# A transformer block on eight cores: an opening with stacks copied part by part, factors spread in pieces, and weight and input loads moved

## The chip, the cores and the metric

The kernel runs on all 8 cores of one Trainium2 chip. The batch of 16 is split, two per core, and each core has all the weights; the cores don't talk to each other. The metric is the time of the slowest core in microseconds of device time, the median over the runs. The chip's engines are TensorE (PE), VectorE (DVE), ScalarE (ACT), GpSimd (POOL) and SyncE (SP), whose queue only issues DMAs here. Each engine works off its own queue in order, and waits on semaphores.

## The reference

For each batch of 1024 rows and width 256: layer norm, attention with 16 heads of 16, a residual, and a feed-forward part with weights rounded to -1, 0 and 1.

```python
def _quantize(W):
    gamma = jnp.mean(jnp.abs(W))
    return jnp.clip(jnp.round(W / (gamma + EPS)), -1.0, 1.0)

# attention, on layernorm(x)
qkv = x @ W_qkv + b_qkv
q, k, v = ...                       # 16 heads of 16
attn = jnp.einsum('bhqd,bhkd->bhqk', q, k) * scale
attn = jnp.where(causal, attn, -jnp.inf)
attn = jax.nn.softmax(attn, axis=-1)
out = jnp.einsum('bhqk,bhkd->bhqd', attn, v) @ W_out + b_out

# feed-forward
h = jax.nn.relu(x @ _quantize(W1).T + b1)
out = h @ _quantize(W2).T + b2

x = x + _layernorm(attention(_layernorm(x)))
x = x + _layernorm(ffn(_layernorm(x)))
```

## The kernel before

**Numbers in three parts.** Products of fp32 accuracy are made of several products of short numbers. Weights and activations are split in hi and lo. q and k are cut in three bf16 parts, HI, MID and LO: ACT writes HI from the bank with the bias added (L1154), DVE takes what is left (`rest`, L1283), ACT rounds it to MID (L1161), and DVE (in the opening) or POOL (in the trips) writes LO (`add_ql`, L838). Six pairs of parts (`PAIRS`) are then stacked on top of each other in the partition dimension, so that one matmul of 96 rows sums all six products: `stack_part` (L850) copies one of 12 parts (six of q into `qst`, six of k into `kst`, 64 KB each) by a DMA, and a 13th DMA writes zeros where the maxima will stand. Rows 96 to 127 of `qst` and `kst` hold factors that mask what lies above the diagonal. They are made by POOL (`make_factors`) and spread over all columns by four DVE copies (`("spread",)`, L1206), two for each of two slots, since groups of heads alternate between slots 0 and 1.

**Stages.** 16 heads are four groups of four; queries come in two chunks of 512. For a group and chunk the maxima products (`s`, L1458) go to a ring of four banks, DVE reduces each to row maxima (`pm`, L1223), splits these in three bf16 parts (`split`), PE transposes them (`nm`), DVE copies them out (`nmT`, L1250), and SP puts them into `qst` by a 12 KB DMA (`stack_max`, L932). Only then the exponent products (`st`, L1421, a ring of three banks) can start, with the maximum already subtracted; ACT takes the exponential (L1130), POOL masks the diagonal tile (L1057), and PE multiplies by v (`pv`, L1437). The order is `opening`, then the trip `first` (attention of batch 0 and preparation of batch 1), the trip `last` (attention of batch 1 and the rest of batch 0), then `closing`.

**What sets the order.** All engines walk the same list of items and do their share of each. For the opening this list is written out (`OPENING`, L333). For the trips `PLAN` gives slot numbers; a slot is one `st` item, and 192 slots make a trip. `("scores", 0, 1): (-4, 9, 8, 13)` says that the maxima products of group 0, chunk 1, are spread over slots -4 to 9, the split comes at slot 8 and the transpose at slot 13. 17 of these 27 products stand in the opening (`s0`). `("warm", n)` items are filler matmuls on PE (`WARM`, L100) whose result nobody reads. SP's queue has an order of its own, in `work` (L939): in the opening all weight loads, then the first stacks, 7 parts on SP and 5 on POOL's queue for chunk 0, 10 and 2 for chunk 1; then the maxima of chunk 0, the stacks of group 1, and so on. The stacks of chunk 1 are cut in two around the maxima's transfer where `before` is 6 and not 13. The mean of the second weight's absolute values is summed by ACT (`gsum`, L1106) and gives `gamma`, by which POOL quantises in pieces (`quant`). v is written by DVE with its bias (L1300) and copied to its layout by POOL (`vcopy`, L1085).

The functions that the change touches, with the lines of the profile:

Of the kernel before, what the change touches and what calls it, by code (L numbers as in the profile page):

```python
# [39 lines left out]
P = 128  # L40
# [39 lines left out]
HW_STACKS = 7  # L80
HW_STACKS_1 = 10
# [13 lines left out]

POOL_QL = ("first", "last")
# [3 lines left out]
WARM = (75, 30, 40, 36, 2)  # L100
# [11 lines left out]
        ("scores", 0, 1): (-4, 9, 8, 13),  # L112
# [8 lines left out]
        ("qk", 1): (10, 13, 26, 28),  # L121
# [9 lines left out]
        ("vcopy", -1): (-20,),  # L131
# [5 lines left out]
        ("quant", 0): (21, 33, 39, 49, 58, 63, 65, 71),  # L137
# [28 lines left out]
        ("qk", 1): (27, 30, 34, 37),  # L166
# [160 lines left out]
def unit_steps(units):  # L327
# [14 lines left out]
    ("warm", 3), ("split", 4, 0), ("nm", 4, 0), ("gsum", 0), ("gsum", 1), ("s0", 0), ("s0", 1), ("s0", 2), ("gsum", 2),  # L342
    ("s0", 3), ("v", 3), ("s0", 4), ("vcopy", 0), ("warm", 4), ("s0", 5), ("warm", 4), ("s0", 6), ("warm", 4), ("s0", 7),
    ("vcopy", 1), ("warm", 4), ("s0", 8), ("gamma",), ("warm", 4), ("s0", 9), ("vcopy", 2), ("warm", 4), ("s0", 10),
    ("warm", 4), ("s0", 11), ("warm", 4), ("s0", 12), ("warm", 4), ("s0", 13), ("warm", 4), ("s0", 14), ("warm", 4),
    ("s0", 15), ("warm", 4), ("s0", 16),
# [23 lines left out]
def transformer_block(nc, x, w_qkv, b_qkv, w_out, b_out, w1, b1, w2, b2, out):  # L370
# [36 lines left out]
    def counted(what, item, name):  # L407
# [8 lines left out]
        if what == "d_take":  # L416
            return item[1:] if kind == "lo" else item if kind in ("v", "s", "nm", "ot", "o", "gamma") else None
# [117 lines left out]
    with ctx:  # L535
# [94 lines left out]
        qk_loaded = sem("qk_loaded")  # L630
        qkv_loaded = sem("qkv_loaded")
        ffn_loaded = sem("ffn_loaded")
# [3 lines left out]
        factors_spread = sem("factors_spread")  # L636
# [25 lines left out]
        rden_done = sem("rden_done")  # L662
        v_copied = sem("v_copied")
# [31 lines left out]
        QK_LOADS, QKV_LOADS, FFN_LOADS = 16 * DK, 16 * (2 * DK + 7), 16 * 5  # L695
# [154 lines left out]
        def stack_part(eng, slot, c, n, done):  # L850

            if n == PARTS:
                eng.wait_ge(factors_spread, 4)
                eng.dma_start(qst[slot][ROW_MAX:ROWS, c, :, :], zeros).then_inc(done, 16)
                return
# [6 lines left out]
            eng.dma_start(dst, src[heads, term, cols]).then_inc(done, 16)  # L862

# [13 lines left out]
        def _(sp):  # L877
# [4 lines left out]

            def load_weights():
                for part in (1, 2):
                    load_qkv(part, qkv_loaded)
                load_bias(sp, 1, qkv_loaded)
                sp.dma_start(bv_row[:, :], b_qkv[2 * D:3 * D].partition_broadcast(P)).then_inc(qkv_loaded, 16)
                sp.dma_start(raw_o, w_out.rearrange("(k p) f -> p k f", p=P)).then_inc(qkv_loaded, 16)
                sp.dma_start(bo_row[:, :], b_out.partition_broadcast(P)).then_inc(qkv_loaded, 16)
                sp.dma_start(y[:, :, :], w1.rearrange("(t p) d -> p t d", p=P)).then_inc(ffn_loaded, 16)  # L890
                for k in range(DK):
                    sp.dma_start(raw_w2[k], w2[P * k:P * (k + 1), :]).then_inc(ffn_loaded, 16)
                sp.dma_start(b1_col[:, :], b1.rearrange("(c p) -> p c", p=P), allow_slow_non_contiguous=True).then_inc(ffn_loaded, 16)
                sp.dma_start(b2_row[:, :], b2.partition_broadcast(P)).then_inc(ffn_loaded, 16)
# [44 lines left out]
            def work(seg):  # L939
                has_a, has_b, has_c = seg.has_a, seg.has_b, seg.has_c  # L940
                if has_b:
                    if not has_c:
                        load_x(seg, range(CH))
                    for g in range(NG):
                        if g < NG - 1 or has_a:
                            before = STACKS // 2 if g == 1 else STACKS
                            stack(seg, g + 1, 1, 0, before)
# [6 lines left out]
                        if g < NG - 2 or has_a:  # L954
                            stack(seg, g + 2, 0, 0, STACKS)
                        if g == 1 and has_c:
                            load_residual(seg.ib)
                        if g >= 2 and has_c:
                            store(seg.ib - 1, g - 2)
                elif has_a:  # L960
# [3 lines left out]
                    load_weights()  # L964

                    stack(seg, NG, 0, 0, HW_STACKS)
# [635 lines left out]
```

## Time and profile before

| what | us |
| --- | --- |
| median of 3 runs | 423.79 (422.04 to 423.91) |
| the profiled execution: its time | 422.0 |
| the profiled execution: span of its slowest core (core 1) | 420.4 |
| spans of its other cores | 417.0 to 418.7 |
| PE busy in the span | 378.9 (90%) |
| DVE busy | 326.4 (78%) |
| ACT busy | 266.9 (63%) |
| POOL busy | 179.5 (43%) |

The profile follows one execution on its slowest core. Times in it are us from the span's start. "Busy" counts the instructions that compute; a wait and the issue of a DMA are not counted. Matmuls overlap, so a row of PE can be longer than its share of PE's stream. The time of the execution is 1.6 us longer than the span. The granted clock is TensorE's, 1.00 for its 2.4 GHz level and 0.50 for its 1.2 GHz level.

### The profile page before, as it was taken

How to read it: one execution, taken by the hardware profiler on the slowest of the kernel's cores; microseconds unless marked ns; L12 is line 12 of the kernel's file. 1: busy time of each engine (PE TensorE's matmuls, PEld its weight loads, DVE VectorE, ACT ScalarE, POOL GpSimd, SP SyncE). 2: the span in 40 equal slices, each digit the busy share in tenths (PEclk: the TensorE clock that was granted, in tenths of full speed). 3: DMA queues.
4: the chain of work that ended last, by engine and by line, in shares of the span. 5: the costliest groups of instructions: out<-in, count | busy, mean ns of one | idle time of the engine just before them, and what ended most of it. 6: DMA issues, size and time to landing. Idle time of an engine off the chain costs nothing.

```text
span 420.4 us, 10914 instructions; the slowest of 8 cores (417.0 to 420.4 us)
## 1 busy us (share of the span) xinstructions
PE 378.9 (90%) x2943; PEld 234.0 (56%) x2943; DVE 326.4 (78%) x705; ACT 266.9 (63%) x586; POOL 179.5 (43%) x274
## 2 busy tenths in 40 slices
PE   5687887999999999999998899999999998797991
PEld 5675634444346555543574455656667662286991
DVE  2869896899999868798878899898698755566763
ACT  0564056765976787686767786855665758648861
POOL 4791215286875724402215644114363335514242
PEclk9699999999999999999999999999999999998997
DMA  6754263022112003202320211023201000100011
GB/s 175 195 127 95 62 149 48 0 74 78 30 57 80 3 6 86 66 3 79 104 79 0 67 51 40 3 78 116 67 1 52 2 3 2 52 2 0 3 51 50
DMA packets 27826, 23.49 MB, mean 56 GB/s; under 512 B 6474, under 2 KB 27402, under 8 KB 27770
## 3 DMA queue, kind: packets, MB, share of 16 engines
q1 hardware_dynamic: 27418, 22.34, 19.6%
q0 software_dynamic: 352, 0.46, 0.5%
q8 instruction: 28, 0.46, 0.4%
q14 instruction: 28, 0.23, 0.2%
HBM read 7.74 MB, written 2.10 MB: 23 GB/s over the span
## 4 chain that ended last, share of the span: by engine, by line
PE 57%; SPq 11%; DVE 10%; issue 7%; POOL 5%; DMA 5%; ACT 3%; ACTq 0%; DVEq 0%; POOLq 0%
PE acc L1437 11%; PE ring_d L1458 11%; PE ring_a L1421 10%; SPq L862 10%; PE ring_a L1552 6%; PE facc L1570 5%; PE ring_d L1381 3%; PE ring_d L1514 3%; DVE pm L1223 2%; DVE stats L1345 2%; DMA qst<-nmT 2%; POOL rstd L1071 2%; PE facc L1458 2%; PE ring_d L1498 2%; DMA xin<-x 1%
## 5 line engine op out<-in xcount | busy, mean ns | idle before, releaser
L1130 ACT ACTIVATE probs<-ring_a 128x512 f32<-128x512 f32 (+3 forms) x384 | 167.6, 494 | 82.3 <-PE ring_a L1421 81.4
L1223 DVE TENSOR_REDUCE pm<-ring_d 128x1 f32<-128x512 f32 (+3 forms) x256 | 158.0, 655 | 21.1 <-PE ring_d L1458 20.1
L1421 PE MATMUL ring_a<-qst,kst 99*128 99x512 bf16 (+3 forms) x384 | 118.2, 327 | 7.5 <-ACT probs L1130 3.6
L1458 PE MATMUL ring_d<-kst,qst 96*128 96x512 bf16 (+4 forms) x484 | 92.1, 275 | 7.2 <-DVE pm L1223 2.5
L1057 POOL TENSOR_SCALAR_AFFINE_SELECT probs<-probs 128x512 f32<-128x512 f32 x64 | 42.4, 663 | 88.3 <-ACT probs L1130 85.0
L1437 PE MATMUL acc<-probs,v 128*17 128x512 f32 (+3 forms) x768 | 77.5, 490 | 0.1
L1458 PEld LDWEIGHTS ring_d<-kst,qst 96*128 96x128 bf16 (+1 forms) x484 | 37.1, 97 | 51.0 <-issue 39.2
L1421 PEld LDWEIGHTS ring_a<-qst,kst 99*128 99x128 bf16 x384 | 35.6, 97 | 47.7 <-issue 36.2
L1223 DVE TENSOR_REDUCE pm<-facc 128x1 f32<-128x512 f32 (+3 forms) x48 | 31.4, 654 | 2.5 <-PE facc L1458 2.3
L730 ACT ACTIVATE r<-ring_a,b_col 128x256 f32<-128x256 f32 x54 | 22.5, 468 | 16.0 <-PE ring_a L1552 15.6
L1068 POOL TENSOR_SCALAR var<-mv 128x2 f32<-128x2 f32 (+1 forms) x20 | 6.6, 332 | 60.3 <-DVE mv L1352 60.1
L752 DVE TENSOR_TENSOR h_lo<-r,h_hi 128x512 fp32r<-128x512 f32 x32 | 24.4, 764 | 5.9 <-ACT h_hi L744 5.7
L1437 PEld LDWEIGHTS acc<-probs,v 128*17 128x17 f32 x768 | 14.5, 96 | 21.7 <-issue 17.0
L1570 PE MATMUL facc<-w2T,h_lo 128*128 128x256 f32 x128 | 23.0, 302 | 1.3 <-DVE h_lo L752 1.0
L1570 PE MATMUL facc<-w2T,h_hi 128*128 128x256 f32 x128 | 22.9, 302 | 0.5 <-ACT h_hi L744 0.4
L1345 DVE BATCH_NORM_STATS2 stats<-y 128x6 f32<-128x256 f32 x48 | 17.9, 416 | 4.5 <-POOL y L765 3.0
L1400 PE MATMUL ring_a<-ident_bf 128*128 128x128 bf16 x205 | 18.8, 261 | 2.3 <-POOL ident_bf L992 2.3
L1071 POOL TENSOR_TENSOR rstd<-var,half_neg 128x2 f32<-128x2 f32 (+1 forms) x22 | 20.6, 936 | 0.0
L1570 PEld LDWEIGHTS facc<-w2T,h_lo 128*128 128x128 f32 x128 | 18.2, 191 | 3.6 <-issue 2.8
L1458 PE MATMUL facc<-kst,qst 96*128 96x128 bf16 (+4 forms) x92 | 17.9, 272 | 2.5 <-DMA qst<-qc 1.3
L1570 PEld LDWEIGHTS facc<-w2T,h_hi 128*128 128x128 f32 x128 | 18.3, 194 | 2.7 <-issue 1.8
L742 POOL CAST h_hi<-r 128x512 fp32r<-128x512 f32 x16 | 10.6, 662 | 20.9 <-ACT r L730 13.7
(176 smaller groups left out, 604.9 us busy)
## 6 DMA issues: line engine op xcount, KB each, us to landing
qst<-qc SPq DMA_DIRECT2D x93, 64.0 KB, 3.1
kst<-kc SPq DMA_DIRECT2D x92, 64.0 KB, 3.0
xin<-x SPq DMA_DIRECT2D x4, 512.0 KB, 6.3
xin<-x SPq DMA_DIRECT2D x2, 1024.0 KB, 5.6
out<-y SPq DMA_DIRECT2D x3, 512.0 KB, 3.6
y<-L_ffn_W SPq DMA_DIRECT2D x1, 1024.0 KB, 10.2
vst<-L_attn_W_qkv SPq DMA_DIRECT2D x6, 128.0 KB, 5.5
hat_y<-L_ffn_W SPq DMA_DIRECT2D x1, 512.0 KB, 11.5
```

The costliest lines, as they stand in the source:

```text
L752: ops.tensor_tensor(h_lo[:, u % HB, :, :], r[:, u % RB, :, :], h_hi[:, u % HB, :, :].bitcast(F32), ALU.subtract).then_inc(h_lo_done, 1)
L862: eng.dma_start(dst, src[heads, term, cols]).then_inc(done, 16)
L1057: nc.gpsimd.affine_select(out=diag, in_=diag, compare_op=ALU.is_ge, fill=0.0, base=0, pattern=[[0, GROUP], [1, P]], channel_multiplier=-1) ...
L1071: nc.gpsimd.tensor_tensor(rstd[:, e, 0:t], var[:, e, 0:t], half_neg[:, 0:t], ALU.pow).then_inc(ln_sems["rstd"][k], 1)
L1130: nc.scalar.activation(probs[seg.buffer(g, s) % PT][:, j, columns(s, off)], bank[:, off:BANK], ACT.Exp, scale=SCALE).then_inc(a_taken, 1)
L1223: nc.vector.tensor_reduce(pm[:, k0 // BANK, i, js[0]:js[-1] + 1], bank[:, 0:w * len(js)].rearrange("p (j w) -> p j w", w=w), AX_X, ALU.max ...
L1345: op = nc.vector.bn_stats(stats[:, e, i, :], src[:, t0 + i, :])
L1421: nc.tensor.matmul(bank[:, off:BANK], kst[g % 2][0:ROWS, j, P * kt:P * (kt + 1)], qst[g % 2][0:ROWS, c, j, off:BANK], start=True, stop=Tru ...
L1437: mm = nc.tensor.matmul(acc[QUAD * j:QUAD * j + HD + 1, off:BANK], v[:, kt, GROUP * (g % NG) + j, 0:HD + 1], probs[seg.buffer(g, s) % PT][ ...
L1458: mm = nc.tensor.matmul(bank[:, n * w + x0:n * w + x1], qst[g % 2][0:rows, i // CT, j, P * (i % CT):P * (i % CT + 1)], kst[g % 2][0:rows, ...
L1552: mm = nc.tensor.matmul(bank[:, QT * i:QT * (i + 1)], w1T[:, k, P * f:P * (f + 1)], a[:, k, cols], start=(n == 0 and k == 0), stop=(n == 1 ...
L1570: mm = nc.tensor.matmul(facc[:, D * t:D * (t + 1)], h[:, u % HB, i, P * t:P * (t + 1)], w2T[:, f, :], start=(f == 0 and not low and t == 0 ...
```

## The change

**Opening.** The list is written anew. `spread` is cut in pieces, one per slot, chunk and tile; those of slot 0 stay on DVE, between the steps that make q and k, and those of slot 1 go to ACT, two of them into slots 6 and 9 of the trip. The statistics of the second half of x stand behind the first `xT_lo`. The numbers of fillers change (75, 30, 40, 36 and twelve times 2 become 112, 8, 96, 12, 16 and 24). The four `v` items are spread between maxima products, are taken by ACT without the bias, and POOL adds the bias when it copies. Only 6 of the 27 maxima products of group 0, chunk 1, stay in the opening; the other 21 go to slots 0 to 13. ACT begins with a dummy exponential.

**First stacks.** `first_stacks` copies a part as soon as the term it needs is there (HI, MID or LO) and shares the 12 parts of each chunk by two lists: 8 on SP, 4 on POOL. The 13th is not written there, before or now.

**Loads and sums.** The qkv weights of v are loaded ahead of those of the second half of q and k, and each group of loads has a semaphore of its own. w1 is loaded between the first stacks of the two chunks; the two halves of w2 with b1 and b2 behind the transfer of the first maxima. `gsum` 0 to 3 and `gamma` move from the opening to slots 2, 12, 18, 21 and 24, and the first `quant` piece from 21 to 26. Three of four `vcopy` items of batch 0 move to slots 16, 30 and 50. x of batch 1 is loaded behind the stacks of group 2, chunk 0, where it stood ahead of the stacks of group 1, chunk 1. The stacks of chunk 1 are cut in two in every group but one.

```diff
-HW_STACKS = 7
-HW_STACKS_1 = 10
+SYNC_STACKS = (((2, 0), (4, 0), (5, 0), (0, 1), (3, 1), (4, 1), (0, 0), (2, 1)),) * 2
+POOL_STACKS = (((3, 0), (1, 0), (5, 1), (1, 1)),) * 2
...
+WHOLE_STACKS = (("first", 2),)
...
-WARM = (75, 30, 40, 36, 2)
+WARM = (112, 8, 96, 12, 24, 16)
...
-        ("scores", 0, 1): (-4, 9, 8, 13),
+        ("scores", 0, 1): (0, 13, 13, 14),
...
+        ("spread", 1, 1): (6, 9),
...
+        def first_stacks(eng, seg, c, stacks, done):
+
+            waited = set()
+            for n, w in stacks:
+                term = PAIRS[n][w]
+                if (term, w) not in waited:
+                    if term == HI:
+                        eng.wait_ge(hi_done, seg.done("hi", "qk", 0, c, w))
+                    elif term == MID:
+                        eng.wait_ge(qm_done, seg.done("ql", "ql", 0, c, w))
+                    else:
+                        eng.wait_ge(ql_done, seg.done("ql", "ql", 0, c, w))
+                    eng.nop(nofuse=True)
+                    waited.add((term, w))
+                stack_part(eng, 0, c, 2 * n + w, done)
+
+        def spread(slot, c, w):
+
+            src = (query_factors, key_factors)[w]
+            if w == 0:
+                dst = qst[slot][ROW_MAX:P, c, :, :].rearrange("p j (n f) -> p (j n) f", f=P)
+                return [(dst, src.unsqueeze(1).to_broadcast([P - ROW_MAX, dst.shape[1], P]))]
+            dst = kst[slot][ROW_MAX:P, :, BANK * c:BANK * (c + 1)].rearrange("p j (n f) -> p j n f", f=P)
+            src = src.unsqueeze(1).unsqueeze(1).to_broadcast([P - ROW_MAX, GROUP, CT, P])
+            return [(dst, src)]
...
-                    if not has_c:
-                        load_x(seg, range(CH))
                     for g in range(NG):
                         if g < NG - 1 or has_a:
-                            before = STACKS // 2 if g == 1 else STACKS
+                            before = STACKS if (seg.name, g) in WHOLE_STACKS else STACKS // 2
                             stack(seg, g + 1, 1, 0, before)
...
                         if g < NG - 2 or has_a:
                             stack(seg, g + 2, 0, 0, STACKS)
+                        if g == 0 and not has_c:
+                            load_x(seg, range(CH))
...
-                    stack(seg, NG, 0, 0, HW_STACKS)
-                    stack(seg, NG, 1, 0, HW_STACKS_1)
+                    load_qkv(2, v_loaded)
+                    load_qkv(1, qkv_loaded)
...
+                    first_stacks(sp, seg, 0, SYNC_STACKS[0], first_stacked[0])
+
+                    sp.wait_ge(pool_stacked[0], 16 * len(POOL_STACKS[0]))
+                    sp.dma_start(y[:, :, :], w1.rearrange("(t p) d -> p t d", p=P)).then_inc(ffn_loaded[0], 16)
+                    first_stacks(sp, seg, 1, SYNC_STACKS[1], first_stacked[1])
                     stack_max(seg, NG, 0)
+                    sp.dma_start(raw_w2[0], w2[0:P, :]).then_inc(ffn_loaded[1], 16)
+                    sp.dma_start(b1_col[:, :], b1.rearrange("(c p) -> p c", p=P), allow_slow_non_contiguous=True).then_inc(ffn_loaded[1], 16)
+                    sp.dma_start(raw_w2[1], w2[P:2 * P, :]).then_inc(ffn_loaded[2], 16)
+                    sp.dma_start(b2_row[:, :], b2.partition_broadcast(P)).then_inc(ffn_loaded[2], 16)
...
+                        if seg.name == "opening" or (seg.name == "first" and g < 0):
+
+                            bias = bv_row[:, HD * h:HD * (h + GROUP)].rearrange("p (j d) -> p j d", d=HD).unsqueeze(1).to_broadcast([P, TT, GROUP, HD])
+                            op = nc.gpsimd.tensor_tensor(dst, src, bias, ALU.add)
...
+            act.wait_ge(const_pool, 4)
+            nc.scalar.activation(gpart[:, 0:1], neg_round[:, 0:1], ACT.Exp)
...
-                            hw = (HW_STACKS, HW_STACKS_1)[i // CT]
-                            need(pe, first_stacked[i // CT], 16 * hw)
-                            need(pe, pool_stacked[i // CT], 16 * (PARTS - hw))
+                            pe.wait_ge(factors_spread[0], 2 * (i // CT + 1))
+                            pe.wait_ge(first_stacked[i // CT], 16 * len(SYNC_STACKS[i // CT]))
+                            pe.wait_ge(pool_stacked[i // CT], 16 * len(POOL_STACKS[i // CT]))
```

DVE in the opening, from the first use of the factors to the first row maxima; before, behind `xT_lo` of the first half of x:

```order
L1206 COPY kst<-factors 32x4096 x2
L1206 COPY qst<-oT 32x4096 x2
L1283 SCALAR_TENSOR_TENSOR rest<-ring_d,bqk_col,qc 128x512
L1283 SCALAR_TENSOR_TENSOR rest<-facc,bqk_col,kc 128x512
L838 TENSOR_TENSOR qc<-rest,qc 128x512
L838 TENSOR_TENSOR kc<-rest,kc 128x512
L1274 TENSOR_TENSOR xT_lo<-ring_d,xT_hi 128x512 x2
L1283 SCALAR_TENSOR_TENSOR rest<-ring_d,bqk_col,qc 128x512
L1283 SCALAR_TENSOR_TENSOR rest<-facc,bqk_col,kc 128x512
```

and now, behind the second half's statistics:

```order
L1416 TENSOR_SCALAR var<-mv 128x4
L1269 COPY kst<-factors 32x4x512
L1347 SCALAR_TENSOR_TENSOR rest<-ring_d,bqk_col,qc 128x512
L1269 COPY qst<-oT 32x2048
L1347 SCALAR_TENSOR_TENSOR rest<-facc,bqk_col,kc 128x512
L853 TENSOR_TENSOR qc<-rest,qc 128x512
L853 TENSOR_TENSOR kc<-rest,kc 128x512
L1338 TENSOR_TENSOR xT_lo<-ring_d,xT_hi 128x512 x2
L1269 COPY kst<-factors 32x4x512
L1269 COPY qst<-oT 32x2048
L1287 TENSOR_REDUCE pm<-facc 128x4
L1287 TENSOR_REDUCE pm<-ring_d 128x2
```

The four long copies of one block have become four short ones, each in front of what the next step needs, and the first reduces stand right behind the last of them.

SP at the end of the first loads; before:

```order
L890 DMA y<-L_ffn_W 128x8x256
L892 DMA hat_y<-L_ffn_W 128x1024
L892 DMA r<-L_ffn_W 128x1024
L893 DMA b_col<-L_ffn_b 128x8x1
L894 DMA b_row<-L_ffn_b 128x256
L847 NO_OP
L862 DMA qst<-qc 16x4x512 [waits ql_done]
L862 DMA kst<-kc 16x4x512
```

and now:

```order
L997 DMA bv_row<-L_attn_b_qkv 128x256
L891 NO_OP [waits hi_done]
L877 DMA qst<-qc 16x4x512 x3
L891 NO_OP [waits hi_done]
L877 DMA kst<-kc 16x4x512 x3
L891 NO_OP [waits ql_done]
L877 DMA qst<-qc 16x4x512
L891 NO_OP [waits ql_done]
L877 DMA kst<-kc 16x4x512
L1001 DMA y<-L_ffn_W 128x8x256 [waits pool_stacked0]
L891 NO_OP [waits hi_done]
L877 DMA qst<-qc 16x4x512 x3
```

The loads of w1, w2, b1 and b2 stood ahead of the first stack and are behind it, and a stack part now waits for its own term (`hi_done`, `ql_done`) and not all for the last LO.

PE in the maxima products of group 0, chunk 1; before:

```order
L1458 MATMUL ring_d0<-kst0,qst0 128x128 x4
L1400 MATMUL ring_a0<-ident_bf 128x128 x2
L1458 MATMUL ring_d1<-kst0,qst0 128x512
L1400 MATMUL ring_a0<-ident_bf 128x128 x2
L1458 MATMUL ring_d2<-kst0,qst0 128x512
L1400 MATMUL ring_a0<-ident_bf 128x128 x2
L1458 MATMUL facc<-kst0,qst0 128x512
L1400 MATMUL ring_a0<-ident_bf 128x128 x2
L1458 MATMUL ring_d0<-kst0,qst0 128x512
L1404 MATMUL ring_d1<-gsum,aT_lo 128x2
L1400 MATMUL ring_a0<-ident_bf 128x128 x2
L1458 MATMUL ring_d2<-kst0,qst0 128x128 x4
```

and now, at the same product:

```order
L1521 MATMUL ring_d1<-kst0,qst0 128x512
L1483 MATMUL ring_a0<-qst0,kst0 128x512
L1521 MATMUL ring_d2<-kst0,qst0 128x512
L1521 MATMUL facc<-kst0,qst0 128x512
L1483 MATMUL ring_a1<-qst0,kst0 128x512
L1521 MATMUL ring_d0<-kst0,qst0 128x512
L1521 MATMUL ring_d1<-kst0,qst0 128x128 x4
L1483 MATMUL ring_a2<-qst0,kst0 128x512
L1521 MATMUL ring_d2<-kst0,qst0 128x128 x4
L1483 MATMUL ring_a0<-qst0,kst0 128x512
L1521 MATMUL facc<-kst0,qst0 128x512
L1521 MATMUL ring_d0<-kst0,qst0 128x512
```

The pairs of fillers between the maxima products (`kst0,qst0`) are gone, and exponent products (`qst0,kst0`) stand among them.

## Rows read from the trace of the kernel before

**Rows 1.** Stretches: us, then busy time of PE, PEld, DVE, ACT, POOL; PEclk, DMA share, GB/s.

```profile
40.00:68.50 28.50, 24.27 (x175) 14.38 (x175) 23.51 (x51) 7.68 (x19) 5.98 (x9) 0.94 0.48 100
68.50:100.00 31.50, 30.46 (x233) 14.45 (x234) 27.83 (x57) 22.73 (x51) 18.87 (x20) 1.00 0.13 36
```

**Rows 2.** Chain that ended last, 0 to 80 us: start us, us, what.

```profile
30.55 4.83 DMA qst<-qc
...
64.94 3.39 DMA qst<-nmT
```

**Rows 3.** ACT in order of time: start us, us, line, op, out<-in, count.

```profile
10.64 1.28 ACT L826 ACT_TABLE_LOAD   x1 [10.64 <-POOL shift L1074]
11.94 2.07 ACT L826 ACTIVATE hat_x<-xin,shift,rstd 128x256 f32<-128x256 f32 x4
...
32.36 1.90 ACT L1106 ACTIVATE att<-y 128x2048 f32<-128x2048 f32 x1
```

**Rows 4.** DVE in order of time, opening and start of the first trip.

```profile
17.62 2.36 DVE L1206 COPY kst<-factors 32x4096 bf16<-32x4096 bf16 x2
19.90 2.77 DVE L1206 COPY qst<-oT 32x4096 bf16<-32x4096 bf16 x2
23.30 0.75 DVE L1283 SCALAR_TENSOR_TENSOR rest<-ring_d,bqk_col,qc 128x512 f32<-128x512 f32 x1 [0.63 <-ACT qc L1154]
...
25.65 1.00 DVE L838 TENSOR_TENSOR kc<-rest,kc 128x512 bf16<-128x512 f32 x1
...
33.69 1.87 DVE L1300 TENSOR_TENSOR vst<-ring_d,bv_row 128x512 f32<-128x512 f32 x3
36.11 0.69 DVE L1223 TENSOR_REDUCE pm<-facc 128x4 f32<-128x512 f32 x1 [0.55 <-PE facc L1458]
...
63.57 0.22 DVE L1250 COPY nmT<-ring_d 48x128 bf16<-48x128 bf16 x1
```

**Rows 5.** PE in order of time, three of its filler groups.

```profile
2.31 6.05 PE L1400 MATMUL ring_a<-ident_bf 128*128 128x128 bf16 x75 [2.31 <-POOL ident_bf L992]
...
15.89 3.41 PE L1400 MATMUL ring_a<-ident_bf 128*128 128x128 bf16 x30
...
23.26 2.40 PE L1400 MATMUL ring_a<-ident_bf 128*128 128x128 bf16 x40
```

**Rows 6.** Stretches of 1 us, same columns as rows 1.

```profile
13.00:14.00 1.00, 0.00 (x0) 0.00 (x0) 1.00 (x4) 1.00 (x3) 0.62 (x3) 0.50 0.87 166
...
40.00:41.00 1.00, 1.00 (x8) 0.83 (x9) 1.00 (x3) 0.00 (x0) 0.00 (x0) 0.52 0.45 129
```

**Rows 7.** POOL in order of time, the v copy and a two-input operation.

```profile
48.23 2.28 POOL L1085 COPY v<-vst 128x512 f32<-128x512 f32 x4 [12.88 <-DVE vst L1300]
...
64.42 1.16 POOL L838 TENSOR_TENSOR qc<-rest,qc 128x512 bf16<-128x512 f32 x1 [0.65 <-ACT qc L1161]
```

**Rows 8.** SP's queue in order of time, issues of DMAs.

```profile
13.33 2.38 SPq L893 DMA_DIRECT2D b_col<-L_ffn_b  x1
15.76 4.50 SPq L894 DMA_DIRECT2D b_row<-L_ffn_b  x1
...
45.52 0.61 SPq L862 DMA_DIRECT2D qst<-qc  x1
...
93.95 0.76 SPq L854 DMA_DIRECT2D qst<-factors  x1
```

**Rows 9.** DVE in order of time, first read of the next batch's x.

```profile
101.31 0.74 DVE L1345 BATCH_NORM_STATS2 stats<-xin 128x6 f32<-128x256 f32 x2
```

**Rows 10.** DMA issues: count, KB each, median us from issue to landing.

```profile
qst<-qc SPq DMA_DIRECT2D x93, 64.0 KB, 3.1
...
xin<-x SPq DMA_DIRECT2D x4, 512.0 KB, 6.3
```

**Rows 11.** PE in order of time, first exponent products of chunk 1, groups 0 and 3.

```profile
68.46 0.38 PE L1421 MATMUL ring_a<-qst,kst 99*128 99x512 bf16 x1 [2.00 <-DMA qst<-nmT]
...
177.59 0.38 PE L1421 MATMUL ring_a<-qst,kst 99*128 99x512 bf16 x1 [0.77 <-DMA qst<-nmT]
```

More of the change, by code:

```diff
@@ L130 @@
         ("v", 3): (145,),
-        ("vcopy", -1): (-20,),
+        ("spread", 1, 1): (6, 9),
+        ("gsum", 0): (2,),
+        ("gsum", 1): (12,),
+        ("gsum", 2): (18,),
+        ("gsum", 3): (21,),
+        ("gamma",): (24,),
+        ("vcopy", -3): (16,),
+        ("vcopy", -2): (30,),
+        ("vcopy", -1): (50,),
         ("vcopy", 0): (150,),
@@ L416, in counted @@
         if what == "d_take":
+            if kind == "v" and name == "opening":
+                return None
             return item[1:] if kind == "lo" else item if kind in ("v", "s", "nm", "ot", "o", "gamma") else None
@@ L1099, in work @@
                     kind, *key = item
-                    if kind == "gsum":
+                    if kind == "spread" and key[0] == 1:
+                        act.wait_ge(factors_made, N_FACTORS)
+                        for dst, src in spread(*key):
+                            op = nc.scalar.activation(dst, src, ACT.Copy)
+                        op.then_inc(factors_spread[1], 1)
+                    elif kind == "v" and seg.name == "opening":
+                        u, = key
+                        if u == 0:
+                            for part in range(3):
+                                act.wait_ge(wqkv_split[part], WQKV_SPLIT[part])
+                        elif u == TT // 2 - 1:
+                            act.wait_ge(wo_split, 2)
+                        act.wait_ge(d_full, seg.done("d", *item))
+                        nc.scalar.activation(vst[:, 2 * u:2 * u + 2, :], ring_d[seg.place("d", item, DR[seg.name])][:, :].rearrange("p (t d) -> p t d", t=2),
+                                             ACT.Copy).then_inc(v_taken, 1)
+                    elif kind == "gsum" and key[0] <= DK:
                         i, = key
-                        act.wait_ge(ffn_loaded, FFN_LOADS)
+                        act.wait_ge(ffn_loaded[i], FFN_LOADS[i])
                         need(act, gamma_step, i)
@@ L1198, in work @@
                         split_qkv(dve, nc.vector, 0)
-                    elif kind == "spread":
+                    elif kind == "spread" and key[0] == 0:
                         dve.wait_ge(factors_made, N_FACTORS)
-                        for tiles, src in ((kst, key_factors), (qst, query_factors)):
-                            for tile in tiles:
-                                dst = tile[ROW_MAX:P].rearrange("p a b -> p (a b)") if tiles is kst else tile[ROW_MAX:P].rearrange("p c a b -> p (c a b)")
-                                dst = dst.rearrange("p (n f) -> p n f", f=P)
-                                nc.vector.tensor_copy(dst, src.unsqueeze(1).to_broadcast([P - ROW_MAX, dst.shape[1], P])).then_inc(factors_spread, 1)
-                    elif kind == "gsum" and key[0] == DK:
+                        for dst, src in spread(*key):
+                            op = nc.vector.tensor_copy(dst, src)
+                        op.then_inc(factors_spread[0], 1)
+                    elif kind == "gsum" and key[0] > DK:
                         dve.wait_ge(gamma_step, 1 + DK)
@@ L1287, in work @@
                         add_ql(dve, nc.vector, seg, item)
[L1288 removed]
+                    elif kind == "v" and seg.name != "opening":
                         u, = key
[L1291 to L1297 removed]
+                        if u == 0:
                             need(dve, v_copied, seg.ia * NG)
@@ L1371, in wait_d_free @@
                 last = seg.last_user("d", item, DR[seg.name])
-                if last:
+                if last and last[0].name == "opening" and last[1][0] == "v":
+                    pe.wait_ge(v_taken, last[1][1] + 1)
+                elif last:
                     pe.wait_ge(d_taken, last[0].done("d_take", *last[1]))
```

72 lines of the change are left out of this document (30 added, 42 removed), and 16 rows, old and new, of the table OPENING.

## The prediction, made before the changed kernel ran

> **What bounds the kernel now.** I read the table of stretches first. From 68.5 us on, PE is busy 30.46 of 31.50 us at full granted clock, and its rows there leave hardly a gap: behind that point the kernel costs what PE has to stream. Between 40 and 68.5 us DVE is busy 23.51 of 28.50 and ACT only 7.68 [rows 1]. So the change can gain only in the first 68 us, and what it gains there lasts to the end if PE's stream behind it stays the same. Next I read the chain of waits: the row maxima begin when the last piece of the first stacks lands (30.55 + 4.83 = 35.38), and a 12 KB transfer of the maxima, issued at 64.94, lands 3.39 later [rows 2]; my marker, the first exponent product of the second chunk of group 0 (PE, 68.46), waits 2.00 for it [rows 11]. Before 35 us the chain is a pipeline of small steps over all engines, so I read each engine's rows in order of time [rows 3 to 7]. Last, the queue on SP [rows 8].
>
> **Up to the first row maxima.** The activation table is loaded when ACT first has data: 1.28 us at 10.64, then four normalisations of 2.07 in all [rows 3]. The dummy exponential loads it while ACT has nothing to do, so hat_x ends at 14.01 - 1.28 = 12.7.
> The Trainium skill (ScalarE: Activation LUTs, What ACT_TABLE_LOAD costs) counts a drain to each load, about 2.66 us in all; the row shows the normalisation starting right at the load's end, 1.30 us behind its start, and by the page's figure the gain would be 1.4 us larger.
> Fillers on PE: 30 took 3.41 us at half clock [rows 5, 6], starting 1.9 us behind hat_x. Now eight (0.9 at half clock, 0.45 at full) start at 14.6, so the first q and k products start at about 15.2 in place of 19.3.
> On DVE four spread copies stand in a block, 2.36 for two of kst and 2.77 for two of qst, from 17.62 to 22.67, ahead of the first rest at 23.30 [rows 4]. Now half a slot's k part (2.36/4 = 0.59) and q part (0.69) go between the two rests (0.75 each), and the other x half's statistics stand ahead of them, ending at about 17.9, shortly behind the factors (ready by 17.62). 17.9 + 0.59 + 0.69 + 1.50 = 20.7, and two LO parts (up to 1.00 each, kc from 25.65) give about 22.4, where they ended at 26.65: 4.2 us.
> Stacks: before, every part waited for the last LO. Now six of SP's eight need only HI, POOL's four need MID, and one issue (0.61, [rows 8]) is left behind the last LO. 23.0 + a landing of 3.1 (median) to 4.83 [rows 2, 10] = 26.1 to 27.8. On POOL the second shift comes first, then four issues: about 26 too, an estimate.
> The second x half pays: ACT normalises it behind the MID copies, from about 21.3, an estimate (23.4 at its end). 96 fillers stand ahead of its transposes: at 2.40 per 40 they take 5.8 us, at 3.41 per 30 they take 10.9 [rows 5]. At full clock they end at about 23.4, with the normalisation; DVE does two xT_lo and two spread halves (1.28) and is free at about 27.3. First reduce: 27.3 in place of 36.11 [rows 4], **8.8 us**.
>
> **From there to the marker.** DVE is nearly always busy, so I count its work. From 36.11 to the second nmT at 63.57 are 27.5 us. Added: two rests and two LO parts of the second half, 0.75 x 2 + about 1.4 = 2.9. Removed: the fourth v (1.87/3 = 0.6), gsum and gamma (0.4), one rest now behind nmT (0.7): 1.7. So 27.3 + 27.5 + 1.2 = 56.0: **7.6 us** are left. Beneath it must fit: PE (11 maxima products move out of the opening into slots 0 to 13, which DVE paces), and ACT, which takes over four v copies, four spread halves and one gsum. The nearest row for a half spread on ACT is 2048 elements in 1.90 us [rows 3]; DVE does it in 0.6 to 0.7.
> The Trainium skill (ScalarE: Activation LUTs, the same section) gives one element per cycle and lane for bf16 as for fp32, an estimate of 1.99 us for 2048: by it the two halves in slots 6 and 9 would cost 0.2 more.
> ACT's idle time [rows 1] holds v and two halves; the other two halves and the gsum inside slots 2 to 12 (5.7) meet 16 exponentials in about 13 us: just full. I charge 0.5.
> SP: the second weight's loads now stand behind the first nmT (at about 38.5 instead of 44.60): four issues. b1's took 2.38, b2's 4.50 while the queue was backed up [rows 8]; less is queued now, so I take 0.6 for it and about 1.2 for each half of w2: 5.4. Then 12 stack issues from about 44 (0.61 to 0.62 each, [rows 8]), zeros, and six more: 57.3. nmT, ready at 56.2, goes at once where it waited behind the whole stack before (63.57 + 0.22 to 64.94). Landing 3.0, near the stacks' median of 3.1 and the 3.39 of this transfer before [rows 2, 10]: marker at **60.3** in place of 68.46, **8.1 us**; with ACT's 0.5, 7.6.
>
> **Behind the marker, on PE's path.** The third gsum (1024 elements, about 1.06) falls at slot 18 where ACT and PE go step by step: -0.8 (0 to -1.1). v copies with bias on POOL: the plain copy took 2.28 for four [rows 7]; a two-input operation of 512 elements took 1.16 there, so three copies in the trip add about 3.5 us to POOL, hidden but where masks are dense: -0.3 (0 to -1.5).
> The Trainium skill (GPSIMD Engine Reference, 4.1 Engine selection) speaks against it: two-input elementwise work is about twice as slow there as on VectorE; by it a copy with addition takes twice the plain one, an estimate of 1.2, as the row says.
> x's load leaves its place ahead of stack (1, 1) on SP and goes behind the zeros of stack (2, 0), issued at 93.95 [rows 8]; two issues push stack (2, 1) by 1.0, which lands as PE wants it: -0.8 (0 to -1). Its data are read by the statistics at 101.31 [rows 9], 6.4 us behind; loads land after 6.3 (median, [rows 10]): a tie. Splitting the stacks of group 3 lets the maxima's transfer pass seven issues: +0.7 of the 0.77 that PE waited [rows 11]; elsewhere nmT's early place only removes idle time of DVE.
> Sum: 8.1 - 0.5 - 0.8 - 0.3 - 0.8 + 0.7 = 6.4, and I take 6.6, since the slowest core's transfers (4.83, 3.39) may fall nearer the median. The profiled execution took 422.0 us (span 420.4); the median is 423.8, 1.8 above. **423.8 - 6.6 = 417.2.** With every price at its bad end (the sum at 3) 421, at its good end (10) 414.
>
> **Rivals.**
> (a) SP becomes the bound. If b2's broadcast stalls again (4.50) or b1's tiny packets hold the queue, 4 us come back at the marker: 421. For it: it stalled once; against, by the sizes in the code: 2 MB were then queued ahead, now 1 MB.
> (b) The clock falls at the first gap. Before, PE paused from 8.4 until hat_x ended at 14.01 and was granted 0.50 from 13 us [rows 5, 6]. 112 fillers end near 10.4, so a pause of 2.4 stays; the pause of 2.00 ahead of 68.46 left the clock whole [rows 1, 11]. If it falls, products and part of the 96 fillers run at half speed and the second x half comes 2.3 later: 419.5.
> (c) Nothing reaches the marker: a landing or POOL's weight splits (now behind its stacks) hold the second chunk's maxima until 45 us and not 38.5, which gives 6 of the 6.6 back: 423.
> (d) Slower: the change removes the 24 fillers between the maxima products. Before, PE was granted 0.52 at 40 us, behind a stretch in which it waited for DVE between such products [rows 6]. In 38 to 56 us PE's own work, by estimate, is some 15 us at full clock and 30 at half, against DVE's 27 maxima of about 0.6. If the clock is low for three quarters of that stretch, PE sets the pace and loses some 9 us: 426. It decides once more than half of the stretch is granted 0.5. Against: 40 to 68.5 was granted 0.94 [rows 1], and the products of v and exponents now lie in the same stretch.
>
> **How the numbers follow.** Forecast 0.60, (a) 0.12, (b) 0.12, (c) 0.07, (d) 0.07, other 0.02. 0.5% is 2.1 us, about what can be told from no change, so faster means below 421.7: the forecast, (b) and most of (a), 0.81; same: (c) and the rest of (a), 0.12; slower: (d), 0.07. Range 413.0 to 422.5: the forecast's bounds with (a) and (b).
>
> **What will show it.** No table load behind the first shift; first reduce at 26 to 29 us; a second nmT issue at 56 to 59 with its data just ready; the marker near 60; granted clock 1.0 from 10 to 60; PE from the marker to the end as long as before (352 us) within 2. Wrong if the fillers end behind the second x half, if ACT's exponentials hold PE in slots 6 to 20, if v's copies delay masks, or if DVE waits for x.

## The result, and the profile after

| | before | changed |
| --- | --- | --- |
| median | 423.05 us (422.04 to 423.91, 5 runs) | 426.59 us (426.29 to 428.3, 5 runs) |
| span of the slowest core in the profiled run | 420.4 us | 424.8 us |
| spans of the other cores | 417.0 to 418.7 us | 419.0 to 424.5 us |

The ratio is 1.0103, with a 95% interval of 1.0073 to 1.0132: the change is **slower by 1.0%**. The forecast was 417.2 us with a range of 413.0 to 422.5. Some executions of these kernels take 1.5% or more above their fastest, mostly with a low granted clock on one die's cores; they are left out of every ratio, median and average over runs below.

The page of the changed kernel, first lines:

```profile
span 424.8 us, 11072 instructions; the slowest of 8 cores (419.0 to 424.8 us)
PE 381.1 (90%) x3006; PEld 235.7 (55%) x3006; DVE 321.7 (76%) x701; ACT 277.2 (65%) x595; POOL 180.4 (42%) x275
```

ACT has 10 us more to do and DVE 5 less, as the change says. Sums over the span do not say where 4 us went; the stretches do. Stretches of the slowest core (columns as in rows 1):

```profile
40.00:68.50 28.50, 24.47 (x166) 13.30 (x165) 24.12 (x48) 21.46 (x38) 7.30 (x8) 0.94 0.48 100
68.50:100.00 31.50, 27.99 (x212) 12.55 (x210) 27.82 (x59) 19.17 (x45) 22.05 (x24) 1.00 0.31 76
100.00:130.00 30.00, 28.16 (x187) 12.91 (x187) 23.30 (x58) 22.41 (x49) 19.94 (x25) 0.89 0.17 51
```

Against [rows 1], PE is busy 27.99 of 31.50 us behind 68.5 where it was busy 30.46, the DMA engines' share there is 0.31 and not 0.13, and the granted clock falls in the stretch behind it. So PE's stream has new gaps behind 68.5 us, where the prediction took it as fixed.

**The opening did what was forecast.** Rows of ACT, DVE and PE of the changed kernel (start, us, engine and line; in brackets the idle time ahead and what ended it):

```profile
9.78 2.07 ACT L841 ACTIVATE hat_x<-xin,shift,rstd 128x256 f32<-128x256 f32 x4 [6.73 <-POOL shift L1111]
20.67 0.69 DVE L853 TENSOR_TENSOR kc<-rest,kc 128x512 bf16<-128x512 f32 x1 [0.23 <-ACT kc L1227]
16.82 5.53 PE L1462 MATMUL ring_a<-ident_bf 128*128 128x128 bf16 x96
27.13 0.69 DVE L1287 TENSOR_REDUCE pm<-facc 128x4 f32<-128x512 f32 x1
58.62 0.22 DVE L1314 COPY nmT<-ring_d 48x128 bf16<-48x128 bf16 x1 [0.61 <-PE ring_d L1529]
61.33 0.38 PE L1483 MATMUL ring_a<-qst,kst 99*128 99x512 bf16 x1
```

No table load stands ahead of hat_x. The 96 fillers run at full clock, and the first reduce is at 27.13 (36.11 in [rows 4]). The second nmT comes at 58.62 and the marker at 61.33, 7.1 us ahead of [rows 11].

**Where it went.** The trace has 384 exponentials on ACT, one per slot and 192 per trip. The start of each is a milestone, the same in all kernels here, so I took the time between such milestones on each core and the mean over the eight cores of the profiled run. These numbers are worked out from the starts of the `probs` rows on ACT:

```
stretch (slots)    before  changed  difference
start to 0          54.12    44.82     -9.30
0 to 16 (marker)    13.49    17.28     +3.79
16 to 32            13.69    15.91     +2.22
32 to 48             9.65     9.67     +0.03
48 to 64            10.68    13.85     +3.17
64 to 80            11.88    12.82     +0.94
80 to 128           38.83    38.83      0.00
128 to 160          24.16    23.51     -0.65
160 to 192          21.42    22.44     +1.02
192 to 224          31.63    29.80     -1.83
224 to 256          27.42    30.35     +2.93
256 to 352          88.99    89.28     +0.28
352 to the end      72.14    73.52     +1.38
span (mean)        418.10   422.09     +3.99
```

5.5 us are won up to the marker, 4.1 are lost between slots 48 and 80, 2.2 between 16 and 32 and 2.9 between 224 and 256; the other rows, gains and losses, sum to 0.2. The first loss, as PE, SP and the chain show it on core 4:

```profile
91.26 0.94 SPq L929 DMA_DIRECT2D xin<-x  x2
96.24 0.77 SPq L960 DMA_DIRECT2D qst<-nmT  x1
```

```profile
92.80 0.62 PE L1521 MATMUL ring_d<-kst,qst 128*128 128x128 bf16 x8 [1.45 <-DMA qst<-factors]
101.52 1.01 PE L1483 MATMUL ring_a<-qst,kst 99*128 99x512 bf16 x2 [3.14 <-DMA qst<-nmT]
249.92 0.38 PE L1521 MATMUL ring_d<-kst,qst 128*128 128x128 bf16 x4 [2.62 <-DMA qst<-factors]
```

```profile
96.24 5.14 DMA qst<-nmT
```

x is issued at 91.26, and the 12 KB with the maxima follow at 96.24. They take 5.14 us to land. On cores 0 to 7 this transfer took 2.33, 5.72, 3.92, 3.61, 5.14, 2.70, 3.61 and 5.72 us; in the kernel before, where no load stood just ahead of it, it took 2.20 to 2.28 us on all eight. (The 3.39 of [rows 2] belongs to the transfer at the marker, and to the core where that one was slowest.) PE stands still for 3.14, and at the end of this wait the granted clock falls. Core 4 and core 5 (0.21 us of the same wait), us 102 to 106 and 106 to 110:

```profile
core 4: us, PE busy (x) PEld busy (x) DVE busy (x) ACT busy (x) POOL busy (x), PEclk, DMA share, GB/s
102.00:106.00 4.00, 4.00 (x12) 1.52 (x10) 1.77 (x8) 3.18 (x7) 3.57 (x6) 0.50 0.09 26
106.00:110.00 4.00, 3.85 (x28) 1.52 (x28) 1.36 (x4) 3.20 (x7) 2.21 (x3) 0.76 0.00 0
```

```profile
core 5: us, PE busy (x) PEld busy (x) DVE busy (x) ACT busy (x) POOL busy (x), PEclk, DMA share, GB/s
102.00:106.00 4.00, 3.44 (x28) 1.39 (x29) 3.09 (x15) 4.00 (x9) 2.88 (x6) 1.00 0.10 26
106.00:110.00 4.00, 4.00 (x28) 1.35 (x31) 3.74 (x13) 3.17 (x7) 3.57 (x5) 1.00 0.01 3
```

The two cores are not at the same products in these stretches, so the counts (x12 and x28) can't be compared. The same piece of work can: the 16 products of the probabilities with v that come next take 1.48 us on core 4 and 0.84 on core 5.

```profile
106.14 1.48 PE L1499 MATMUL acc<-probs,v 128*17 128x256 f32 x16
103.30 0.84 PE L1499 MATMUL acc<-probs,v 128*17 128x256 f32 x16
```

The wait for the maxima was 3.93, 3.14 and 4.02 us on cores 1, 4 and 7, and these are the three slowest cores of the run (423.5, 424.8, 424.5). On cores 0 (none) and 5 (0.21) it hardly exists, and these are the two fastest (419.7, 419.0), although the clock fell on them too, and on core 2: it was 0.50 from 93 to 96 us, behind the earlier wait for the zeros.

### The profile page after: what moved, and what is told of

It reads as the page before. It is cut to its first block, busy times and chain, and to the rows that moved or that the text cites. A ratio compares the mean times of both kernels' runs of the same rounds, so it can differ in the third digit from the quotient of the medians.

```text
span 424.8 us, 11072 instructions; the slowest of 8 cores (419.0 to 424.8 us)
## 1 busy us (share of the span) xinstructions
PE 381.1 (90%) x3006; PEld 235.7 (55%) x3006; DVE 321.7 (76%) x701; ACT 277.2 (65%) x595; POOL 180.4 (42%) x275
## 4 chain that ended last, share of the span: by engine, by line
PE 58%; DVE 10%; SPq 9%; issue 7%; ACT 5%; POOL 5%; DMA 4%; ACTq 0%; DVEq 0%; POOLq 0%
PE acc L1499 12%; PE ring_a L1483 11%; PE ring_d L1521 11%; SPq L877 8%; PE ring_a L1615 5%; PE ring_d L1443 5%; PE facc L1633 4%; PE ring_d L1577 3%; DVE pm L1287 2%; DVE stats L1405 2%; PE facc L1521 2%; POOL rstd L1108 2%; DMA qst<-factors 2%; PE ring_d L1561 2%; PE ring_d L1536 1%
## 5 line engine op out<-in xcount | busy, mean ns | idle before, releaser
L1483 PE MATMUL ring_a<-qst,kst 99*128 99x512 bf16 (+3 forms) x384 | 121.5, 335 | 8.1 <-ACT probs L1196 4.2
L1499 PE MATMUL acc<-probs,v 128*17 128x512 f32 (+3 forms) x768 | 78.5, 497 | 0.2
L743 ACT ACTIVATE r<-ring_a,b_col 128x256 f32<-128x256 f32 x54 | 22.5, 467 | 17.1 <-PE ring_a L1615 16.7
L1405 DVE BATCH_NORM_STATS2 stats<-y 128x6 f32<-128x256 f32 x48 | 17.9, 416 | 4.8 <-POOL y L778 3.3
L1633 PEld LDWEIGHTS facc<-w2T,h_lo 128*128 128x128 f32 x128 | 17.9, 189 | 4.3 <-issue 3.7
L1462 PE MATMUL ring_a<-ident_bf 128*128 128x128 bf16 x268 | 17.5, 229 | 2.3 <-POOL ident_bf L1031 2.3
```

Source lines behind the costliest of these rows:

```text
L743: op = nc.scalar.activation(dst, src, ACT.Relu, bias=bias)
L1405: op = nc.vector.bn_stats(stats[:, e, i, :], src[:, t0 + i, :])
L1483: nc.tensor.matmul(bank[:, off:BANK], kst[g % 2][0:ROWS, j, P * kt:P * (kt + 1)], qst[g % 2][0:ROWS, c, j, off:BANK], start=True, stop=Tru ...
L1499: mm = nc.tensor.matmul(acc[QUAD * j:QUAD * j + HD + 1, off:BANK], v[:, kt, GROUP * (g % NG) + j, 0:HD + 1], probs[seg.buffer(g, s) % PT][ ...
L1633: mm = nc.tensor.matmul(facc[:, D * t:D * (t + 1)], h[:, u % HB, i, P * t:P * (t + 1)], w2T[:, f, :], start=(f == 0 and not low and t == 0 ...
```

## The experiments

No run undid a single piece of the opening, the sums' slots or the split of the stacks; what is said of those rests on rows alone. The four runs share one set of runs of the kernel before, whose median there was 422.13 us. The changed kernel was timed apart from them (1.0103), so the kernels are compared by their ratios to before. The spans of all cores are known for each run. Their averages tell two things apart that the metric mixes, how long a core takes and how far the slowest lies above the others:

| kernel (runs) | mean of the eight cores, us | slowest core, us |
| --- | --- | --- |
| before (26) | 418.4 | 420.7 |
| changed (5) | 421.8 | 425.0 |
| x's load early again (11) | 419.0 | 421.9 |
| old q and k slots in the second trip (6) | 420.2 | 423.5 |
| both undone (11) | 418.2 | 421.3 |
| x's load in the queue's gap (9) | 417.2 | 419.1 |

### x's load early again

```diff
                 if has_b:
+                    if not has_c:
+                        load_x(seg, range(CH))
                     for g in range(NG):
...
-                        if g == 0 and not has_c:
-                            load_x(seg, range(CH))
```

> The changed kernel with one part undone: the load of the next batch's x stands again ahead of the stacks of group 1, chunk 1. Theory A (the x load is the thief): behind it stands the 12 KB transfer of the maxima (issued 96.24), which PE waits up to 4.0 us for at 101.5, and on five cores the granted clock then falls or the reduces start late. Then this wait is under 0.5 us on all cores, and the time is about 423.5 (3 us under the changed kernel's 426.6). Theory B (the loss near 100 us is the queue of stack issues itself, x or not): the wait on the maxima's transfer stays above 1 us and the time is within 1 us of 426.6. If the x load pushes stack (1, 1) instead, the maxima products of group 1, chunk 1 start later by its two issues and the gain is smaller, 424.5.

Measured: 423.07 us, ratio 1.0050 (1.0018 to 1.0082), so about half of the loss is gone (1.03% to 0.50%, 2.2 us). No core waits for the maxima near 100 us any more, and slots 48 to 64 take 10.87 in place of 13.85 (before: 10.68). The transfer of the maxima lands in 2.21 to 2.38 us on all eight cores, in place of 2.33 to 5.72. Theory A holds; B would have kept the wait. What B named is there too, only smaller. PE of core 5:

```profile
92.26 0.61 PE L1521 MATMUL ring_d<-kst,qst 128*128 128x128 bf16 x8 [1.33 <-DMA qst<-factors]
102.83 0.38 PE L1521 MATMUL ring_d<-kst,qst 96*128 96x512 bf16 x1 [0.38 <-DMA qst<-factors]
243.32 0.38 PE L1521 MATMUL ring_d<-kst,qst 128*128 128x128 bf16 x4 [1.40 <-DMA qst<-factors]
```

All eight cores wait 0.71 to 1.33 us for the zeros of stack (2, 0) near 93 us, and 1.40 to 2.80 for those near 245. On the slowest core, the wait near 104 is 1.42, the clock falls, and slots 64 to 80 take 15.9 where the others take 11.9 to 12.5.

### Old q and k slots in the second trip

```diff
-        ("qk", 1): (27, 33, 36, 37),
+        ("qk", 1): (27, 30, 34, 37),
```

> The changed kernel with one part undone: in the second trip the q and k products of the second column half are at slots 27, 30, 34, 37 again and not 27, 33, 36, 37. Theory C (these slots set when the stack of group 2, chunk 0, can be issued): its first issue, 22.0 us behind the maxima's copy of group 1, chunk 0, in the changed kernel and 17.9 before, goes back to 18; PE's wait of 1.4 to 2.6 us for the zeros of that stack near 250 us goes to under 0.5, the fall of the granted clock behind it on four cores goes too, and the time is 1.5 to 3 us lower than the changed kernel's, about 424.5. Rival: the wait comes from crowded transfers, so it stays, and the time is within 0.5 us of 426.6.

Measured: 424.95 us, ratio 1.0091 (1.0060 to 1.0123). By time this is not told apart from the changed kernel's 1.0103. By stretches it is plain: slots 224 to 256 take 27.47 (27.41 to 27.51 on all cores) in place of 30.35 (28.90 to 32.46), no core waits for those zeros, and the clock no longer falls there. But slots 192 to 224 take 31.21 in place of 29.80. So the new slots win 1.4 us there and give 2.9 back: net 1.5 lost, at the low end of what theory C gave, since it had not seen the gain. By the ratios the gain is 0.5 us, outside the 1.5 to 3 that was expected; that the stretches are right rests on all eight cores of one execution each, and on the mean of the cores over the runs (420.2 against 421.8). The x load's loss is untouched; PE of core 0:

```profile
100.96 0.78 PE L1483 MATMUL ring_a<-qst,kst 99*128 99x512 bf16 x2 [2.49 <-DMA qst<-nmT]
```

### Both undone

The edits of the two kernels above together.

> Both parts undone (x load early, old slots of the second trip). If A and C both hold and add up: about 421, under both kernels, with the opening's gain at the marker (first exponent product of group 0, chunk 1, near 61) kept up to the end but for some 2 us that PE loses between 61 and 77 us. If the gain of the opening is lost by something else (a clock that falls in any case, ACT's sums in slots 2 to 18), 423 or more.

Measured: 422.13 us, ratio 1.0030 (0.9991 to 1.0069): no difference to before can be told. The ratio puts it at 423.4, so by time the expected 421 was missed, and the other outcome that it names (423 or more) came. The two gains do add on the mean of the cores, which is 418.2 against 418.4 before; what is left is the distance of the slowest core, 3.1 us above that mean against 2.3. Its runs scatter from 420.2 to 426.1, with the median core always at 416.8 to 419.0 and the slowest at up to 424.3. The profiled execution is the fastest of them (420.21), so what the slow core loses in the runs of 424 to 426 is not seen. Waits for the zeros are there even so. PE of core 2, the slowest:

```profile
93.36 0.62 PE L1521 MATMUL ring_d<-kst,qst 128*128 128x128 bf16 x8 [1.12 <-DMA qst<-factors]
104.34 0.38 PE L1521 MATMUL ring_d<-kst,qst 96*128 96x512 bf16 x1 [0.83 <-DMA qst<-factors]
```

Two cores also wait for the second maxima again at the marker, 0.93 us on core 1 and 0.61 on core 5, since the x load now lies some 7 us ahead of that transfer, with stack parts between them; it took 3.31 and 2.99 us to land there, and 2.2 to 2.4 on the other six cores:

```profile
63.14 0.38 PE L1483 MATMUL ring_a<-qst,kst 99*128 99x512 bf16 x1 [0.93 <-DMA qst<-nmT]
```

### x's load in the queue's gap

```diff
                             if g == 0 and has_c:
                                 load_residual(seg.ib - 1)
+                            if g == 0 and not has_c:
+                                load_x(seg, range(CH))
                             stack_max(seg, g + 1, 0)
...
-                        if g == 0 and not has_c:
-                            load_x(seg, range(CH))
```

with the old q and k slots of the second trip.

> Old slots in the second trip, and the x load in SP's idle stretch: behind the last zeros of stack (1, 1) (64.3 us) and ahead of the maxima of group 1, chunk 0 (80.5), where 16 us pass with nothing issued. Theory A expects x landed by about 72 us, in nobody's way: no wait for a maxima transfer near 100 us, and a time 0 to 1 us below the kernel with x early, about 420.5. If it is the number of bytes in flight anywhere that matters, not their place, it is no better than the kernel with x early.

Measured: 420.97 us, ratio **0.9974 (0.9952 to 0.9996)**, the best of the kernels here: 1.1 us under the kernel before and 1.3% under the changed one. It differs from the kernel with the old slots (1.0091) in the place of x's load alone, and that is worth 1.2%, about 4.9 us. SP of its slowest core shows where the load stands:

```profile
64.62 0.75 SPq L869 DMA_DIRECT2D qst<-factors  x1
65.47 0.94 SPq L929 DMA_DIRECT2D xin<-x  x2
81.57 0.77 SPq L960 DMA_DIRECT2D qst<-nmT  x1
```

15 us without another issue lie behind it, and no core waits more than 0.14 us for a maxima transfer anywhere between 60 and 112 us. Slots 48 to 64 take 11.3 us here and 11.2 with x early and the old slots, so in that stretch the gap is no better than the early place; what it adds is at the marker, where nobody waits now, and in the distance of the slowest core (1.9 us above the mean, the least of all). Against the kernel with both undone the ratio is 0.6% lower, but its runs overlap with that one's better half, so the size of this step stays uncertain; the intervals, 0.9991 to 1.0069 and 0.9952 to 0.9996, overlap by a hair. The waits for the zeros are still there, on core 1 for instance:

```profile
93.28 0.62 PE L1521 MATMUL ring_d<-kst,qst 128*128 128x128 bf16 x8 [1.51 <-DMA qst<-factors]
104.04 0.38 PE L1521 MATMUL ring_d<-kst,qst 96*128 96x512 bf16 x1 [0.61 <-DMA qst<-factors]
```

## Why the prediction was wrong

**The bound.** "From 68.5 us on PE's stream bounds" was true of the kernel before only, and there with nothing to spare. The clearest sign is the first maxima product of group 2, whose zeros three cores waited for before, by 0.17 to 0.22 us, and all wait for now (0.80 to 1.49). SP's queue bounds there: on core 4 it issues from 80.54 to 92.20 us without a pause of over 0.2. SP of core 4, changed and before:

```profile
80.54 0.75 SPq L960 DMA_DIRECT2D qst<-nmT  x1
86.03 1.74 SPq L877 DMA_DIRECT2D kst<-kc  x1
90.41 0.75 SPq L869 DMA_DIRECT2D qst<-factors  x1
```

```profile
83.38 0.70 SPq L932 DMA_DIRECT2D qst<-nmT  x1
92.00 0.76 SPq L854 DMA_DIRECT2D qst<-factors  x1
```

Behind the maxima's transfer stand 12 parts and then the zeros. PE wants the zeros 10.7 to 10.9 us behind the issue of the maxima, on all cores and in both kernels, and they land 2.3 to 2.5 us behind their own issue. So PE does not come earlier against the queue than it did: both moved up together. What changed is that the zeros are issued 9.14 to 9.90 us behind the maxima, where it was 8.47 to 8.62, and nearly all of it is one issue of a 64 KB part that takes 1.05 to 1.82 us; before, none in this series took over 0.61. Each of the four kernels of the experiments has such an issue there too, on every core (0.91 to 1.87), and PE waits the longer the longer it is. The kernel before also has issues of this length (1.50 at 96.12 on core 4), but behind these zeros, where nobody waited. What puts it into the series now is not known, and no run tried it.

That the marker's gain "lasts to the end if PE's stream stays the same" was the assumption that failed: of 5.5 us at the marker on the mean of the cores, the kernel with x in the gap still holds 2.4 at slot 352, and the changed kernel is 2.6 late there. From the marker to the end it takes 363.5 us on core 4, where the prediction had 352 within 2.

**Opening, step by step.** Right: hat_x ended at 11.9 (forecast 12.7); second LO at 21.4 (22.4); fillers at full clock, ended at 22.4 (23.4); first reduce 27.13 (27.3). The clock kept 1.00 from 10 to 48 us on this core. Rival (b) did come on one core of eight: core 7 was granted 0.50 from 13 to 14 us, behind a wait of 2.05 for hat_x, and its first exponential came at 45.5 where the mean is 44.8. Core 1, with the clock whole, was as late (45.6), so at most 0.7 us can be put down to the clock, and not the 2.3 that (b) charged. Rival (d) falls too: 0.74 and 0.83 in 48 to 56 us is far from half of 38 to 56 us at the low level, and core 5, without that dip, passed the marker within 0.2 us of core 4. Rival (c) falls, since the marker came at 61.33.

**To the marker: 2.6 us short in the second nmT**, 58.62 against 56.0. I had counted DVE's work as nearly all that passes there. DVE in fact idles between the steps, 0.64 us for PE at 29.84, 0.60 at 36.32, 0.59 and 0.71 at 41.55 and 44.15, and some more, since the maxima products alternate with v and q/k products in the new order. In exchange SP was not the bound: the second weight's two halves, b1 and b2 took 1.95 us of SP, not 5.4.

```profile
40.31 0.38 SPq L1004 DMA_DIRECT2D hat_y<-L_ffn_W  x1
40.74 0.42 SPq L1005 DMA_DIRECT2D b_col<-L_ffn_b  x1
41.21 0.58 SPq L1006 DMA_DIRECT2D r<-L_ffn_W  x1
41.83 0.43 SPq L1007 DMA_DIRECT2D b_row<-L_ffn_b  x1
```

So rival (a), as I placed it, was wrong, and its first words (SP becomes the bound) were right at another place, some 30 us later. The 57.3 that I gave for the end of SP's issues was also more than its own terms add up to: 44, 18 issues of 0.62 and one of 0.76 make 55.9. The transfer of the second maxima went out 0.1 us behind its data and landed in 2.27 us, not 3.0. So three errors nearly cancel, 2.6 us late in the data, 1.0 early in the queue and 0.7 early in the landing: the marker came at 61.33, forecast 60.3.

**The gain at the marker was read off one core.** 8.1 us was the difference to the 68.46 of core 1. Over the eight cores the marker's exponential stood at 67.6 before, and at 62.1 now: 5.5. PE of core 4 in the kernel before:

```profile
66.35 0.38 PE L1421 MATMUL ring_a<-qst,kst 99*128 99x512 bf16 x1 [1.58 <-DMA qst<-nmT]
```

Core 1 was the slowest in good part because of its opening: 1.3 of the 2.3 us that it ended above the mean of the cores stood at the marker. Much of what a faster opening wins on such a core is won only until the next-slowest one sets the time.

**x's load, costed at -0.8, cost about 3.** This is the step that failed most. I costed the two issues (1.0 us of SP) and the readers of x (a tie at 101.31), but not what the load does to the next small transfer on the same queue, the maxima of group 1, chunk 1, issued 5 us behind it. On core 4 these were ready 0.5 us ahead of their issue, and the rest of the 3.14 that PE waited is the longer landing (5.14 against 2.3). Undoing it alone gave 3.0 us in slots 48 to 64 (2.2 us of the time). The statistics never waited for x; that part was right.

**The q and k slots of the second trip, costed at nothing.** The line ("qk", 1): (27, 33, 36, 37) stood in the change, and the prediction passed over it, nor does the diff of the first part show it. In the second trip it moves the first issue of the stack of group 2, chunk 0, from 17.9 to 22.0 us behind the maxima's copy of group 1, chunk 0, so its last issue is late by 3.3 us on the mean and PE waits 1.38 to 2.62 us for the zeros; on several cores the clock falls there too (0.57 in 245 to 250 us on core 6). Net 1.5 us.

**gsum, -0.8 (0 to -1.1).** The stretch from slot 16 to 32 lost 2.2. PE's rows show 1.26 us of wait for `rest` of k, then 0.75 for the exponentials behind the third sum, which took 1.14 with its read:

```profile
63.41 0.33 PE L1521 MATMUL ring_d<-kst,qst 96*128 96x256 bf16 x2 [1.26 <-DVE rest L1347]
66.32 0.38 PE L1483 MATMUL ring_a<-qst,kst 99*128 99x512 bf16 x1 [0.75 <-ACT probs L1196]
```

```profile
64.55 1.05 ACT L1172 ACTIVATE att<-r 128x1024 f32<-128x1024 f32 x1
65.50 0.19 ACT L1172 ACTIVATION_READ_ACCUMULATOR att<-r 128x1 f32 x1
```

The sum's own share was forecast within 0.1. The wait for DVE ahead of it was not seen; it was there in every kernel with the new opening (15.8 to 15.9 us in all of them against 13.7). One more line of the change bears on it that neither the prediction nor the first part names: in the first trip the q and k products of the second half of the heads, first chunk, went from slots 10 and 13 to 13 and 14, so that `rest` of k now stands on DVE behind the first reduces of the next maxima, which PE reaches only at 61. No run put these slots or the sums back, so this is read from the rows only.

**Smaller terms.** A half spread on ACT took 1.91 us, as the row of 2048 elements said, and both of the trip's lay ahead of the marker:

```profile
49.96 1.91 ACT L1153 ACTIVATE qst<-oT 32x2048 bf16<-32x2048 bf16 x1
52.96 1.91 ACT L1153 ACTIVATE kst<-factors 32x2048 bf16<-32x2048 bf16 x1
```

A v copy with bias took 1.27 us on POOL against 0.57 without (2.28 for four), as estimated, and nobody waited for one:

```profile
44.69 1.27 POOL L1128 TENSOR_TENSOR v<-vst,bv_row 128x512 f32<-128x512 f32 x1 [9.09 <-ACT vst L1164]
```

The Trainium skill (GPSIMD Engine Reference, 4.1 Engine selection) has two-input work on GpSimd at about half of VectorE's speed and one-input work at about the full rate; the trace agrees, with a factor of 2.2 between 1.27 and 0.57. The price was real and stayed hidden. The split of group 3's stacks: 0.65 us came in slots 128 to 160 (forecast 0.7), but 160 to 192 lost 1.02, where PE waits for the zeros of the other half. All kernels with the split show both (23.5, and 22.3 to 22.5), so the net is about nothing; that the split causes the second was not tried.

**Still open.** Behind slot 352 every kernel with the new opening takes 0.9 to 1.4 us longer, though nothing in that part of the plan was altered. About 0.8 of it appears 39 us behind the last exponential, with a wait of 0.75 for `h_lo`, and a clock that falls near 382 us on six of the eight cores and not four accounts for some more (about 1 us on a core that has it). What moved h_lo isn't known.

## What to carry to other kernels

When an early stage gets faster, take every transfer behind it that has no visible wait and ask how much slack it had: issue, landing and first reader, on the queue that feeds it. A stretch without waits shows that the transfers come in time, not that there is slack: here one issue that took 1.2 us longer than its neighbours was enough for a wait on every core. A large load that nobody is waiting for belongs in the queue's own gap, several landings ahead of any small transfer on the critical path; costing its issue time and its reader is not enough. And where the metric is the slowest of eight cores, work out a gain on all of them: here the page's core overstated it by 1.6 us.

## What the runs showed of the hardware

A 12 KB transfer issued 5 to 6 us behind a 1 MB load took 2.33 to 5.72 us from issue to landing on the eight cores of one execution, and the wait that it caused ran from none to 4.02 us. The same transfer took 2.2 to 2.4 us on all cores of the kernels where no load stood close ahead of it. With the load 16 us ahead of the next such transfer nobody waited. Most issues of a 64 KB part took 0.57 to 0.66 us on SP, and now and then one took 0.9 to 2.1. The spread differs from run to run: the slowest core was core 4, 4, 7, 3 and 6 in the five runs of the changed kernel. In the three cores with a wait of 3.1 us or more the granted clock then fell to its 1.2 GHz level, and of the others some with 1.5 us kept theirs. So the price of a late transfer is not its wait: slots 48 to 80 on core 4 took 28.3 us against 22.5 on the same core before, 5.8 more, for 4.6 us of waits (1.45 and 3.14).
